# Expert weights loaded one half at a time, paced by the blocks that have gone through

### Which function is being tuned?

```python
logits = xf @ router_w.T
topk_vals, topk_idx = jax.lax.top_k(logits, TOP_K)          # TOP_K = 2 of 8
topk_weights = jax.nn.softmax(topk_vals, axis=-1)
gate = jax.nn.silu(jnp.einsum('nd,edf->enf', xf, w1))        # d = 512, f = 256
value = jnp.einsum('nd,edf->enf', xf, w2)
expert_out = jnp.einsum('enf,efd->end', gate * value, w3)
tok = jnp.arange(n_tokens)[:, None]
selected = expert_out[topk_idx, tok]
out = jnp.sum(selected * topk_weights[..., None], axis=1)
```

### Which lines change?

SyncE no longer issues the eight halves at once. Before each it reads a count from a new table, half_after, and waits until so many blocks have gone through the multiplication by w3. The count is 3, 5, 7, ... 17 for the eight halves, or the number of blocks of the first four experts where that is less. TensorE raises the semaphore down_full once at its start, so that the wait value is never zero; VectorE's wait on it is one higher. VectorE computes the table by one added operation on eight elements. The waits for a landed expert now stand behind its own two loads.

```diff
+        half_after = sb("half_after", [1, 8], U32)
...
             for e in range(4, NE):
                 for half in range(2):
+                    k = 2 * (e - 4) + half
+                    through = sp.value_load(half_after[0:1, k:k + 1], min_val=1, max_val=NBLOCK + 1)
+                    sp.wait_ge(down_full, through)
+                    sp.sem_inc(sp_held, 1)
                     load_half(sp, halves, halves_dram, halves_in, e, half)
-            for e in range(4, NE):
                 sp.wait_ge(halves_in[e], 2 * 16)
                 sp.sem_inc(experts_loaded, 1)
...
             step(V.tensor_reduce(last_b[:], prod[:], AX.X, ALU.add))
+            V.tensor_scalar(half_after[:], col[0:1, 3:19:2], last_b[0:1, 3:4], 1.0, ALU.min, ALU.add)
...
-                dve.wait_ge(down_full, b + 1)
+                dve.wait_ge(down_full, b + 2)
...
         def _(pe):
+            pe.sem_inc(down_full, 1)
             pe.wait_ge(tables_known, 4)
```

### What does the profiler show before the change?

One profiled execution on the slowest core, in us unless ns is written; L12 is line 12 of the kernel. 1 busy time (PEld: TensorE's weight loads), 2 busy tenths in 40 slices (PEclk: granted clock), 3 DMA queues, 4 the chain that ended last, 5 costly groups with the idle time before them and its releaser, 6 DMA issues. The chain is left out here.

```text
span 1371.2 us, 33146 instructions
## 1 busy us (share of the span) xinstructions
PE 1306.1 (95%) x10531; PEld 1033.4 (75%) x10532; DVE 813.6 (59%) x1722; ACT 777.4 (57%) x3019; POOL 563.0 (41%) x682
## 2 busy tenths in 40 slices
PE   6999999999999879999999999998489999999997
PEld 5998888988889758777777777776356766666665
DVE  5645555445555558888888888986534343343443
ACT  6767677676676648777777777776112222222221
POOL 2556554544545222324444444445523333333333
PEclk9999999999999989999999999998699999999999
DMA  7143333433223224434443333335896565555564
GB/s 286 43 163 128 124 115 106 131 107 115 92 99 100 90 66 152 153 135 146 162 175 125 138 123 131 131 109 169 293 312 113 103 102 101 105 100 102 107 99 79
DMA packets 82750, 179.25 MB, mean 131 GB/s; under 512 B 11296, under 2 KB 12832, under 8 KB 82080
## 3 DMA queue, kind: packets, MB, share of 16 engines
q1 hardware_dynamic: 49904, 98.87, 21.4%
q0 software_dynamic: 23152, 61.93, 19.3%
q10 hardware_dynamic: 9648, 17.88, 4.8%
HBM read 93.93 MB, written 89.49 MB: 134 GB/s over the span
## 5 line engine op out<-in xcount | busy, mean ns | idle before, releaser
L1661 POOL DMA_INDIRECT out<-d_y,d_idx_out x71 | 110.9, 1562 | 245.2 <-DMA out<-d_y,d_idx_out 168.3
L1071 ACT ACTIVATE b_probs<-ab_bank,b_neg_max 128x128 f32<-128x128 f32 x512 | 182.1, 402 | 31.0 <-DVE b_neg_max L1186 31.0
L266 ACT ACTIVATE a_probs<-ab_bank,a_neg_max 128x64 f32<-128x64 f32 x512 | 153.2, 414 | 76.5 <-DVE a_neg_max L363 76.5
L1784 PE MATMUL d_bank<-halves,d_xg_T_hi 128*128 x568 | 185.9, 408 | 2.3 <-DVE d_xg_T_lo L1720 2.3
L456 PE MATMUL ab_bank<-a_x_hi,wqkv_hi 128*128 128x256 f32 x512 | 144.6, 282 | 12.3 <-DVE wqkv_lo L315 9.8
L456 PE MATMUL ab_bank<-a_x_hi,wqkv_lo 128*128 128x256 f32 x512 | 144.3, 282 | 0.0
L456 PE MATMUL ab_bank<-a_x_lo,wqkv_hi 128*128 128x256 f32 x512 | 144.2, 282 | 0.0
L1724 DVE TENSOR_TENSOR d_hidden<-d_gate,d_bank 128x256 f32<-128x256 f32 x71 | 29.9, 421 | 189.6 <-ACT d_gate L1601 189.6
L266 ACT ACTIVATION_READ_ACCUMULATOR a_probs<-ab_bank,a_neg_max 128x1 f32 x512 | 139.6, 307 | 0.0
L1799 PE MATMUL d_bank<-weights_arena,d_hidden_T 128*128 x284 | 135.7, 601 | 3.7 <-ACT d_hidden_T L1605 3.7
L259 ACT ACTIVATE a_k_blk<-ab_bank,a_bqk_sb 32x256 f32<-32x256 f32 x256 | 119.5, 467 | 32.7 <-PE ab_bank L456 29.5
(11 more groups left out here) (242 smaller groups left out, 3450.2 us busy)
## 6 DMA issues: line engine op xcount, KB each, us to landing
r_xrows<-xs_dram ACTq DMA_DIRECT2D x67, 260.5 KB, 2.8
halves<-halves_dram SPq DMA_DIRECT2D x16, 1024.0 KB, 12.7
a_x_raw<-x_pairs SPq DMA_DIRECT2D x16, 512.0 KB, 4.1
weights_arena<-w POOLq DMA_DIRECT2D x32, 256.0 KB, 3.3
h_dram<-h_out SPq DMA_DIRECT2D x32, 256.0 KB, 2.0
next_h<-h_dram SPq DMA_DIRECT2D x32, 256.0 KB, 2.7
h1b_dram<-h1b_out SPq DMA_DIRECT2D x32, 256.0 KB, 4.1
halves_dram<-chunk_hi POOLq DMA_DIRECT2D x32, 256.0 KB, 2.3
```

The costliest lines, as they stand in the source:

```text
L266: last = nc.scalar.activation(probs[a][:, h, :], bank[2 * a + i][:, (h % 8) * SEG:(h % 8 + 1) * SEG], ACT.Exp, bias=neg_max[a][:, h:h + 1] ...
L1071: last = nc.scalar.activation(probs[:, g, j, :], bank[g][:, j * P:(j + 1) * P], ACT.Exp, bias=neg_max[:, h:h + 1], accum_out=sums[:, h:h + 1])
L1661: pool.indirect_dma_start(out_dram, bass.IndirectOffsetOnAxis(idx_out[slot][:, 0:1], 0), y[par][:], None, compute_op=ALU.add).then_inc(add ...
L1784: last = nc.tensor.matmul(bank[2 + par][:], x[:, kt], w, start=n == 0, stop=n == 3 * KT - 1)
```

### How fast was the old version?

| | before |
|---|---|
| median of three runs | 1374.62 us (1373.54 to 1374.99) |
| the profiled execution's own time | 1372.92 us |
| its span in the profile | 1371.2 us |
| TensorE busy (matmuls) | 1306.1 us, 95% |
| VectorE, ScalarE, GpSimd busy | 59%, 57%, 41% |
| mean granted TensorE clock | 0.98 of full |
| loads of halves, issue to landing | 16 of 1024 KB, median 12.7 us |

### What was expected?

TensorE should bound the first expert blocks at 5.16 us each, but stalled behind serial scatters slowed by the load burst. Sum: 1374.6 − 8.1 (stall) + 0.2 (VectorE operation) = 1366.7 us, 8 times in 10 between 1364.8 and 1370.2.

### Faster or slower?

New time over old: 0.9928, so faster.

The changed kernel takes 1365.14 us (median of four runs, 1363.45 to 1365.87) against 1374.80 us for the kernel before beside it: a ratio of 0.9928, with a 95% interval of 0.9916 to 0.9941, or 9.7 us less. The profiled execution took 1365.63 us, its span is 1363.9 us.

What follows compares the result with a forecast made beforehand.

Steps and rivals of the forecast that it cites:

- the stall is 8.1 us and that the change takes it away: First expert blocks: blocks 5 to 7 take 18.42 us for two blocks instead of 10.32; the change saves 8.1 us.
- paced loads lengthen a scatter but cost nothing: Later loads may stretch a scatter, but from block 4 on about 5 us of delay costs nothing.
- The way to the other side: Eight loads each stretch a scatter by 3.7 us, unabsorbed: 29.6 us less 8.1 won, 1396 us; slower had chance 0.03.
- no load comes late: Last load sent after block 17, about 90 us in; expert 4 first needed at about half of 71 blocks.
- the added VectorE operation costs about 0.2 us: One small VectorE operation on the path before the tables adds about 0.2 us.
- the sum: Whole kernel: 1374.6 − 8.1 + 0.2 = 1366.7 us.

### Why was the prediction right, and why it was 1.6 us short?

The forecast was 1366.7 us, faster, and 1365.14 us was measured. The main cause is shown. In the kernel before, each of the first four scatters (GpSimd's indirect DMAs that add a block's result to the output) waits for the one before, and the burst of eight 1 MB loads stretched the first two from 4.7 to 8.4 and 9.6 us, longer than a block of 5.17 us. GpSimd fell behind, ScalarE waited up to 9.2 us for its indices, and TensorE stalled. Of the 8.1 us that the stall cost, TensorE stood idle for 5.0 us (0.40, 1.84 and 2.76 us); the other 3.1 us, by subtraction, go with the lower clock that followed: the granted clock was 0.66 of full in 1020 to 1030 us, and the four multiplications by w3 that took 1.88 us elsewhere took 3.78 us. With the burst left where it was and only the first scatters allowed to overlap, the kernel before took 1366.38 instead of 1374.37 us, its scatters as slow as ever (8.2 us in the median). With the burst kept whole but sent after five blocks the changed kernel took 1364.72 us. Either side of the meeting can be moved; moving one is enough.

Point by point:

- **That the stall is 8.1 us and that the change takes it away: right, nearly.** The two long block periods came down from 18.42 to 10.94 us. 0.7 us over the 10.27 us of two undisturbed blocks stayed. The first two paced loads are sent at 1010.6 and 1020.9 us and meet the third and fourth scatter, which are still serial and take 6.5 and 7.7 us; the row load that ScalarE could only send at 1022.92 us, behind them, took 5.9 us, and the transposes that need it began at 1028.86 us. The forecast put no price on this. The changed kernel with its new tile reserved last, which is the pacing without any moved tile, gained 7.2 us of the 7.9 us forecast. In its trace the chain that ended last does run from the third scatter (6.22 us) through a row load of 7.04 us to the late transposes.
- **That paced loads lengthen a scatter but cost nothing: right once the scatters are no longer serial.** Scatters beside a load took up to 7.7 us in the changed kernel. The way to the other side (each of eight loads adds 3.7 us and nothing absorbs it, 1396 us) is refuted: with the whole burst beside them, scatters of 7.4 to 9.3 us cost TensorE 0.3 us in all, as two are in flight and even the longest needs only 9.3 / 2 = 4.7 us a block, less than the block's 5.135 us.
- **That no load comes late: right.** The last half left SyncE at 1083.1 us and halves landed in at most 8.5 us, 17 blocks in; no long block period stands after the first ten.
- **That the added VectorE operation costs about 0.2 us: right in size, never isolated.** It took 0.23 us, and the step between its neighbours' starts grew from 0.25 to 0.39 us, so it added 0.14 us there.
- **What the sum lacked: a term of about 2.2 us.** The new table is a tile of 32 bytes a partition, and it moves all tiles reserved after it. The block period fell from 5.167 to 5.135 us, 2.2 us over 70 blocks. The kernel before with this tile and nothing else had the short period; the changed kernel with the tile reserved last had the long one again and took 1367.64 us, 2.5 us more. 7.2 + 2.5 = 9.7 us is the whole gain, but only because the same difference is split in two. The check from the traces is this: the stall fell by 8.1 − 0.7 = 7.4 us and the shorter period gives 2.2 us, 9.6 us together, where the two spans from the first block's transposes to the end differ by 9.5 us. A line of the diff that looked like bookkeeping gave a quarter of the gain. The two errors of the forecast go opposite ways, 0.7 us too much for the stall and 2.2 to 2.5 us left out for the tile; without the tile the time, 1367.64 us, would have lain in the forecast's range of 1364.8 to 1370.2 us too, so the hit isn't luck.
- **The stall's size was read from one execution.** In the kernels that kept both the burst and the series it was 8.1, 9.1, 10.7 and 12.6 us. The profiled execution of before took 1372.92 us, 1.7 us under its median, and it has the smallest of these stalls, but it also reached its first block the earliest of all (982.96 us, the others up to 985.22 us). Whether 8.1 us is low for a typical run stays open.

### What carries over to other kernels?

Look for DMAs that are in series and short enough only while nothing else uses the DMA engines. Here a bulk load beside them nearly doubled them (4.7 to 8.4 and 9.6 us), and whether that cost anything depended on how many might be in flight, at 340 to 370 GB/s either way. Then either keep the load away from the serial stretch or let two go at once, where the rows they add to are known to differ; a fine schedule for the load was not needed here (1364.72 us in one burst against 1365.14 us paced). And when a change reserves a tile, compare the period of an untouched, steady stretch before and after, and try the change with its tile reserved last, before the schedule gets the credit.

### What did the runs show of the hardware that was not expected?

TensorE's rate goes with where tiles lie in SBUF. In the steady stretch the matmuls of the transposed rows with the expert weights are the ones that differ: at the full clock, with no wait, four blocks took 20.67 us or 20.54 us, and the value goes with the 32-byte tile: the short one in the three kernels that reserve it ahead of the others, the long one in the five that don't, with and without the burst. The compiled programs put the high part of the transposed rows at byte 192,864 of a partition before and at 192,832 after: 32 bytes past a multiple of 64, and on one. Moving only the tiles behind the transposed rows changed nothing. So it is the transposed rows or one of the small tiles ahead of them; they weren't moved one by one, and that the 64 bytes are the reason is a guess. The Trainium skill, SBUF — State Buffer, Operand start alignment, says that an operand need only start at a multiple of its element size, and that this is about legality and not speed. The runs agree that either place is legal, and show that the two layouts are not equally fast.

Such an effect is easily missed: it is 0.6% of a block, 405 against 403 ns in the mean of one of these matmuls with the high part, and 2 us of the program.
